# Attention with a k sum and a two-layer FFN on 8 cores: products with the k sum read its PSUM bank, and three stages change places

**Trace summary.** How to read it: one execution, slowest core, us unless ns; L and a number is a source line. 1 busy time by engine, 2 the same in 40 slices (tenths; PEclk the granted TensorE clock), 3 DMA queues, 4 the chain that set the end, 5 groups by cost and what they waited for, 6 DMA issues and landing times.

```text
span 85.9 us, 1130 instructions; the slowest of 8 cores (77.2 to 85.9 us)
## 1 busy us (share of the span) xinstructions
PE 80.6 (94%) x382; PEld 68.1 (79%) x382; DVE 55.3 (64%) x115; ACT 41.8 (49%) x62; POOL 44.5 (52%) x64
## 2 busy tenths in 40 slices
PE   6999999999999999999999999999999999999800
PEld 6978456666888999887798888888889999999700
DVE  0000499976997699779488898877776049444460
ACT  5000014434969889937654786988550001732220
POOL 2000068998789035003552468198419999843320
PEclk9999998888888888888888888888888888888886
DMA  1989999998300985900000000000002998025111
GB/s 21 281 214 321 341 240 290 360 214 287 152 0 8 126 118 74 169 1 4 0 0 0 0 8 0 0 4 0 0 0 40 172 168 121 0 95 210 61 61 61
DMA packets 4854, 9.07 MB, mean 106 GB/s; under 512 B 368, under 2 KB 3056, under 8 KB 4848
## 3 DMA queue, kind: packets, MB, share of 16 engines
q1 hardware_dynamic: 2736, 6.90, 26.3%
q0 software_dynamic: 2112, 2.10, 17.2%
HBM read 5.85 MB, written 1.05 MB: 80 GB/s over the span
## 4 chain that ended last, share of the span: by engine, by line
PE 91%; issue 2%; DVE 2%; POOL 1%; POOLq 1%; DVEq 0%
PE ps L255 86%; PE ps L319 3%; PE ps L348 2%; POOLq L35 1%; POOL rstd L826 1%; DVE stats L701 1%; DVE xs L699 1%; DVE xs L709 0%; POOL shift L831 0%; DVE mv L703 0%; DVEq L698 0%
## 5 line engine op out<-in xcount | busy, mean ns | idle before, releaser
L255 PE MATMUL ps<-w2q,h_hi 128*128 128x256 f32 x64 | 17.1, 305 | 0.0
L255 PE MATMUL ps<-w2q,h_lo 128*128 128x256 f32 x64 | 17.1, 305 | 0.0
L760 POOL TENSOR_TENSOR qk_pre<-qk_pre,qk_max 128x512 f32<-128x512 f32 x8 | 9.3, 1171 | 11.6 <-DVE qk_max L585 11.6
L255 PEld LDWEIGHTS ps<-w2q,h_lo 128*128 128x128 f32 x64 | 14.1, 220 | 0.0
L255 PEld LDWEIGHTS ps<-w2q,h_hi 128*128 128x128 f32 x64 | 14.1, 220 | 0.0
L793 POOL TENSOR_TENSOR h_lo<-qk_pre,h_hi 128x512 fp32r<-128x512 f32 x8 | 11.2, 1803 | 3.3 <-ACT qk_pre L528 3.3
L580 DVE TENSOR_TENSOR qk_pre<-ps,rest_sb 128x512 f32<-128x512 f32 x8 | 5.5, 685 | 11.1 <-PE ps L255 11.1
L462 ACT ACTIVATE qk_exp<-qk_pre 128x512 f32<-128x512 f32 x8 | 5.0, 631 | 15.2 <-POOL qk_pre L760 15.2
L255 PE MATMUL ps<-x_hi,w1q 128*128 128x512 f32 x32 | 11.1, 444 | 0.0
L533 ACT ACTIVATE xs<-xs,shift,rstd 128x256 f32<-128x256 f32 x7 | 4.2, 601 | 13.6 <-POOL shift L831 13.6
L255 PE MATMUL ps<-x_lo,w1q 128*128 128x512 f32 x32 | 10.8, 433 | 0.0
(11 more groups left out here) (82 smaller groups left out, 144.5 us busy)
## 6 DMA issues: line engine op xcount, KB each, us to landing
w<-w_t SPq DMA_DIRECT2D x4, 512.0 KB, 12.4
xs<-bo_b_rows POOLq DMA_DIRECT2D x4, 512.0 KB, 6.0
xs<-x SPq DMA_DIRECT2D x2, 512.0 KB, 11.7
xt_second<-x_second SPq DMA_DIRECT2D x1, 512.0 KB, 7.0
wvo<-wvo_t SPq DMA_DIRECT2D x1, 512.0 KB, 12.6
out<-xs SPq DMA_DIRECT2D x1, 512.0 KB, 3.0
out<-xs SPq DMA_DIRECT2D x4, 128.0 KB, 1.9
lead_sb<-lead_second SPq DMA_DIRECT2D x1, 384.0 KB, 5.1
```

The lines of the kernel that those rows point to most:

```text
L255: return nc.tensor.matmul(dst, lhs, rhs, start=start, stop=stop)
L760: nc.gpsimd.tensor_tensor(heads(qk_pre[:, j, :]), heads(qk_pre[:, j, :]), qk_max[:, j, :].unsqueeze(2).to_broadcast([P, 2 * HEADS, HD]), A ...
```

**Timings so far.**

| what | value |
|---|---|
| time, median of 2 runs | 88.53 us (88.41 to 88.66) |
| profiled execution: its own time, span of its slowest core | 87.73 us, 85.9 us |
| cores 0 and 1: span, granted clock | 77.2 and 77.4 us, 0.984 and 0.986 |
| cores 2 to 7: span, granted clock | 85.2 to 85.9 us, 0.822 to 0.840 |
| busy on core 4: PE, DVE, ACT, POOL | 80.6 (94%), 55.3 (64%), 41.8 (49%), 44.5 (52%) us |
| copy of a k sum (ACT L491), one | 0.37 us |
| bias and mask of kv (DVE L624 twice, L627), one batch | 0.61 and 0.42 us |
| product of q with the k sum (DVE L593), one batch | 1.22 us |

**Computes.**

```python
# x: (16, 512, 256), 16 heads of 16, FFN width 1024
q, k, v = proj(Wq, bq), proj(Wk, bk), proj(Wv, bv)
q_kern = exp(q - q.max(-1)); k_kern = exp(k - k.max(-1))
kv = einsum('bhsd,bhse->bhde', k_kern, v)
k_sum = k_kern.sum(axis=2)
denom = einsum('bhqd,bhd->bhq', q_kern, k_sum) + 1e-06
y = einsum('bhqd,bhde->bhqe', q_kern, kv) / denom[..., None]
x = layernorm(x + (y @ Wo.T + bo))
quant = lambda W: clip(round(W / (mean(abs(W)) + 1e-5)), -1, 1)
h = relu(x @ quant(W1).T + b1)
x = layernorm(x + h @ quant(W2).T + b2)
```

**Patch.** The product of q with the k sum reads the sum from its PSUM bank instead of from a copy in SBUF. ScalarE then multiplies the sum with the bias of v (two activations per batch), and VectorE adds that to kv in one operation where it had two. TensorE does m of batch 0 ahead of the transposes of its q, and kv of batch 1 behind both output products of batch 0; the sum of W2 comes behind the transposes. An output product goes through both row tiles with the first half of m, then with the second half. ScalarE rounds W1 behind the copies of batch 0, and its copies of batch 1 alternate. On VectorE the finish of kv moves behind the next product with the k sum (batch 0) and behind the second residual (batch 1).

```diff
@@ -293,7 +293,8 @@
             def kv_product(b):
 
                 pe.wait_ge(gt_ready, b + 1)
-                pe.wait_ge(ksum_ready, b + 1)
+
+                pe.wait_ge(bv_k_sum, ND * b + ND)
 
                 if b == 1:
                     pe.wait_ge(w_scaled, 1)
@@ -322,12 +323,13 @@
 
             def o_product(b, t):
 
-                for j in (2 * t, 2 * t + 1):
-                    for c in range(ND):
-                        pe.wait_ge(m_ready, ND * b + c + 1)
-                        pe.wait_ge(qt_ready, ND * b + c + 1)
-                        last = mm(ps[:, O[b][t], (j % 2) * D:(j % 2 + 1) * D],
-                                  q_t[b][:, c, j * P:(j + 1) * P], m[b][:, c, :], c == 0, c == ND - 1)
+                for c in range(ND):
+                    pe.wait_ge(m_ready, ND * b + c + 1)
+                    pe.wait_ge(qt_ready, ND * b + c + 1)
+                    for j in (2 * t, 2 * t + 1):
+
+                        last = mm(ps[:, O[b][t], (j % 2) * D:(j % 2 + 1) * D], q_t[b][:, c, j * P:(j + 1) * P],
+                                  m[b][:, c, :], c == 0 and j % 2 == 0, c == ND - 1 and j % 2 == 1)
                 last.then_inc(o_done, 1)
 
             def second_weight_total():
@@ -428,12 +430,12 @@
             k_total(1)
             kv_product(0)
             g_half(1, 1)
+            m_product(0)
+            q_transpose(0)
             second_weight_total()
-            q_transpose(0)
-            m_product(0)
-            kv_product(1)
             o_product(0, 0)
             o_product(0, 1)
+            kv_product(1)
             q_transpose(1)
             m_product(1)
             o_product(1, 0)
@@ -483,26 +485,26 @@
                 act.wait_ge(w_rounded, 2 * i + half + 1)
                 nc.scalar.activation(w_part(wq, i, half), w_part(w, i, half), ACT.Sign, bias=rounder[:, 1:2]).then_inc(w_quant, 1)
 
-            def k_sum_out(b):
-                act.wait_ge(ksum_done, b + 1)
-                if b == 1:
-
-                    act.wait_ge(w_scaled, 1)
-                nc.scalar.copy(k_sum[b][:, :], ps[:, KV[b], 0:D]).then_inc(ksum_ready, 1)
+            def bv_times_k_sum(b):
+                act.wait_ge(s_w["consts"], 16)
+
+                act.wait_ge(q_times_ksum, b + 1)
+                for h in range(ND):
+                    d = slice(h * P, (h + 1) * P)
+                    nc.scalar.activation(bv_sum[b][:, d], ps[:, KV[b], d], ACT.Identity,
+                                         scale=bv_col[:, h:h + 1]).then_inc(bv_k_sum, 1)
 
             def gt_out(b):
                 act.wait_ge(g_done, ND * b + ND)
                 nc.scalar.copy(gt[b][:, :, :], halves(ps[:, G[b], :])).then_inc(gt_ready, 1)
 
-            def m_out(b):
-                for h in range(ND):
-                    act.wait_ge(m_done, ND * b + h + 1)
-                    nc.scalar.copy(m[b][:, h, :], ps[:, M[b][h], 0:D]).then_inc(m_ready, 1)
-
-            def qt_out(b):
-                for c in range(ND):
-                    act.wait_ge(qt_done, ND * b + c + 1)
-                    nc.scalar.copy(q_t[b][:, c, :], ps[:, QT[b][c], :]).then_inc(qt_ready, 1)
+            def m_out(b, h):
+                act.wait_ge(m_done, ND * b + h + 1)
+                nc.scalar.copy(m[b][:, h, :], ps[:, M[b][h], 0:D]).then_inc(m_ready, 1)
+
+            def qt_out(b, c):
+                act.wait_ge(qt_done, ND * b + c + 1)
+                nc.scalar.copy(q_t[b][:, c, :], ps[:, QT[b][c], :]).then_inc(qt_ready, 1)
 
             def normalise1(b):
 
@@ -537,23 +539,26 @@
                 exp_tile(0, j)
             exp_tile(1, 0)
             exp_tile(1, 1)
-            k_sum_out(0)
             exp_tile(1, 2)
+            bv_times_k_sum(0)
+            exp_tile(1, 3)
             sums(0)
-            exp_tile(1, 3)
             gt_out(0)
             sums(1)
-            k_sum_out(1)
+            bv_times_k_sum(1)
+            gt_out(1)
+            for h in range(ND):
+                m_out(0, h)
+            for c in range(ND):
+                qt_out(0, c)
             w_round(0, 0)
             w_clip(0, 0)
-            gt_out(1)
-            qt_out(0)
-            m_out(0)
             w_round(0, 1)
             w_clip(0, 1)
+            for c in range(ND):
+                qt_out(1, c)
+                m_out(1, c)
             w_round(1, 0)
-            qt_out(1)
-            m_out(1)
             w_clip(1, 0)
             x1_high(0)
             w_round(1, 1)
@@ -589,9 +594,9 @@
                 qk_top(b, j)
 
             def q_by_k_sum(b):
-                dve.wait_ge(ksum_ready, b + 1)
+                dve.wait_ge(ksum_done, b + 1)
                 nc.vector.tensor_tensor(qk_sum[:, :, :], qk_exp[b][:, :, 0:D],
-                                        k_sum[b][:, :].unsqueeze(1).to_broadcast([P, NJ, D]),
+                                        ps[:, KV[b], 0:D].unsqueeze(1).to_broadcast([P, NJ, D]),
                                         ALU.mult).then_inc(q_times_ksum, 1)
 
             def denominators(b):
@@ -617,13 +622,11 @@
             def kv_finish(b):
 
                 dve.wait_ge(kv_done, b + 1)
+                dve.wait_ge(bv_k_sum, ND * b + ND)
+                nc.vector.tensor_tensor(kv_raw[b][:, :], ps[:, KV[b], D:2 * D], bv_sum[b][:, :], ALU.add).then_inc(kv_biased, 1)
                 if b == 0:
                     dve.wait_ge(s_w["consts"], 16)
-                for h in range(ND):
-                    d = slice(h * P, (h + 1) * P)
-                    nc.vector.scalar_tensor_tensor(kv_raw[b][:, d], k_sum[b][:, d], bv_col[:, h:h + 1],
-                                                   ps[:, KV[b], D + h * P:D + (h + 1) * P], ALU.mult, ALU.add).then_inc(kv_biased, 1)
-                dve.wait_ge(kv_biased, ND * b + ND)
+                dve.wait_ge(kv_biased, b + 1)
                 nc.vector.tensor_tensor(heads(kv_t[b][:, :]), heads(kv_raw[b][:, :]),
                                         mask.unsqueeze(2).to_broadcast([P, HEADS, HD]), ALU.mult).then_inc(kv_ready, 1)
 
@@ -719,16 +722,16 @@
             den_reciprocals(0)
             q_normalise(0)
             weight_scale(0)
+            q_by_k_sum(1)
             kv_finish(0)
-            q_by_k_sum(1)
             denominators(1)
             den_reciprocals(1)
             weight_scale(1)
             q_normalise(1)
-            kv_finish(1)
             residual1(0, 0)
             statistics1(0, 0)
             residual1(0, 1)
+            kv_finish(1)
             statistics1(0, 1)
             normalise1(0, 0)
             normalise1(0, 1)
@@ -845,8 +848,8 @@
             k_over_tiles(0, 1)
             qk_less_top(0, 3)
             k_over_tiles(0, 2)
+            k_over_tiles(0, 3)
             qk_less_top(1, 0)
-            k_over_tiles(0, 3)
             qk_less_top(1, 1)
             qk_less_top(1, 2)
             qk_less_top(1, 3)
```

More of the change, by code:

```diff
@@ L82, in attention_ffn_block @@
         gt = per_batch("gt", [P, ND, D])
-        k_sum = per_batch("k_sum", [P, D])
+        bv_sum = per_batch("bv_sum", [P, D])
         kv_raw = per_batch("kv_raw", [P, D])
@@ L150, in attention_ffn_block @@
         ksum_done = sem("ksum_done")
-        ksum_ready = sem("ksum_ready")
+        bv_k_sum = sem("bv_k_sum")
         g_done = sem("g_done")
```

**Forecast.** The prediction took TensorE on the throttled, last-ending core as the bound. Its terms, 0.3 + 0.1 - 0.1 = +0.3 us, were cut to +0.2 us, giving 88.7 us, range 87.9 to 89.5, with 0.86 for within 2%.

**Outcome.** Change in run time: +0.5%.

The kernel takes 88.83 us after the change (median of 30 runs, 88.22 to 89.60) against 88.32 us before (27 runs, 87.67 to 88.66): a ratio of 1.005, with a 95% interval of 1.0026 to 1.0075. It is slower by half a per cent, a small and real loss. The profiled execution took 88.64 us. The experiments ran on another chip, which granted the kernel before full clock on 204 of 232 cores, so cores of one granted clock are compared there and not medians of mixed executions.

What follows compares the result with a forecast made beforehand.

Steps and rivals of the forecast that it cites:

- What bounds the kernel: TensorE on throttled core 4, busy 5.00 of every 5.00 us; copies and additions taken off other engines counted as 0.
- The wait for the copies of q ahead of batch 0's output products: TensorE, batch 0: with kv of batch 1 moved behind, the first output product waits about 0.3 us for copies of q.
- The wait at the transposes of x1: Finish of kv of batch 1 between residual and statistics on VectorE delays normalised rows 0.5 to 1 us; 0.1 us counted.
- The gap ahead of batch 1's output products: TensorE weight loads: the 0.41 us gap may go as products start with m's first half; about 0.1 us gained.
- The sum: Two new waits less one gap, 0.3 + 0.1 - 0.1 = +0.3 us, cut to +0.2 us.
- the cut: Reduction of the summed loss from +0.3 to +0.2 us, since waits overlap with queued products.
- That the cores at full clock don't matter: Cores 0 and 1 at full clock end at 77.2 and 77.4 us, so what they gain moves nothing.

**Why the prediction held, and which of its steps did not.**

- **The time.** The forecast was 88.7 us with a small loss, and 88.83 us was measured, slower by a ratio of 1.005. That the figures lie 0.1 us apart is partly luck: the forecast was +0.2 us on a start of 88.53 us (two runs), where the kernel before takes 88.32 us (27 runs), and the loss was 0.51 us. A start 0.2 us too high made up for most of a loss 0.3 us too small. The main cause of the loss is the order on TensorE: kv of batch 1 no longer stands between m of batch 0 and the output products of batch 0, and two waits that it covered or made short are open. On throttled cores (granted clock 0.81) the stretch from the first product of G to the first hidden product grew from 24.93 to 25.44 us, by 0.51 us, and everything behind it took 37.48 us in both. With kv alone put back ahead of the output products, both waits were gone in the traces at full clock (14.29 us against 15.00 us with the full change, from the second half of batch 1's G to the first hidden product), and on another chip throttled cores took 86.22 us (16 cores) against 86.20 us before the change (26 cores) and 86.72 us with the full change (4 cores). No throttled core was traced with kv put back.
- **What bounds the kernel.** The claim was that work taken off ScalarE and VectorE is worth nothing on a throttled core, since PE (TensorE) is never free. It held: with the bank reads and the single addition alone, in the old order on TensorE, throttled cores took 86.08 us (12 cores) against 86.15 us of the kernel before. The product of q with the k sum took 1.20 us out of PSUM, against 1.22 us out of SBUF. The Trainium skill, page "VectorE: DVE Perf Modes", section "Why PSUM operands drop a tier", says that a PSUM operand caps a VectorE operation in fp32 at 1x. Here the read out of PSUM was no slower than the one out of SBUF, by the two times above.
- **The wait for the copies of q ahead of batch 0's output products, forecast at 0.3 us.** It held. The sum of W2 and the output products grew by 0.25 + 0.07 = 0.32 us. At full clock the trace of the changed kernel names the copy of q as the releaser of the first output product, after 0.21 us of idle PE.
- **The wait at the transposes of x1 for rows normalised 0.5 to 1 us later, forecast at 0.1 us.** This step failed in its place. The transposes of x1 did not wait on throttled cores: 2.22 us from the output product to them before and after, and counted from the first product of G the first normalised rows came 0.23 us later. The late finish of kv struck earlier, at m of batch 1, whose weights waited 0.20 us for the masked kv. The time from the transposes of q to m grew by 0.10 us. With kv of batch 1 put between the two output products and its finish ahead of the second residual, this wait vanished (1.05 us again at the same clock).
- **The gap ahead of batch 1's output products, forecast to vanish for a gain of 0.1 us.** This step failed. The weight load still waits 0.41 us for the copy of m, as before: the output product began with the first half of m before the change too, and that copy cannot begin earlier. The start of the products came 0.12 us later after the start of m, because m's own weights were no longer loaded ahead. At full clock the gap did shrink, from 1.17 to 1.06 us between m and its output product, once kv was put back or between; with the full change it was 1.16 us.
- **The sum.** +0.3 + 0.1 - 0.1 was cut to +0.2 us; the stages show 0.32 + 0.10 + 0.12 - 0.03 = +0.51 us. The loss was 0.3 us larger than forecast. The waits did not overlap with queued work as the cut assumed, and a gap booked as a gain of 0.1 us was a loss of 0.12 us.
- **That the cores at full clock don't matter.** True of the chip that was forecast for, where the cores at full clock end at some 78 us and the others at some 86 us. On the second chip, where the kernel before had full clock on 204 of 232 cores, it is false. There the kernel before took 79.83 us and the change 85.12 us (median of six runs each), mostly because 32 of its 48 cores had a mean clock of 0.88 to 0.90 (the traced ones fell to 0.81 at some 35 us), which none of the 232 cores of the kernel before had. Cores that stayed at full clock were also slower, 77.89 us against 76.90 us. The stretch up to the first hidden product didn't cause this: from the first product of G it takes 22.01 us after and 21.97 us before, as a wait ahead of the second half of G got shorter while the two new waits opened. The first layer did, from its first product to the first of the second layer 15.98 us before and 17.55 us after (at 0.81 it takes 18.35 us in both). With the bank reads alone it took 15.97 us on cores at full clock, and with the new order alone 17.54 us, so the order makes this loss and not the read. In the trace of a full-clock core the chain there leaves PE and runs over ScalarE's rounding of W2, now late behind that of W1, to GpSimd's product with W2, which waits 2.70 us for it (0.35 us on a full-clock core before the change), to the rstd (the reciprocal deviation of layer norm 1) queued behind, and on to VectorE:

```profile
39.01 1.16 ACT w2q L486
...
40.30 1.05 POOL b1w_two L812
...
42.16 0.67 POOL rstd L791
```

  With kv put back the first layer still takes 17.55 us, so this loss is not kv's. That within the new order it is the place of the rounding was read from the chain and not tried.

**What to carry to other kernels.**

Before a stage is moved off a saturated engine's list, ask what its time was hiding: here 1.07 us of kv products covered the copies of q, and their early place gave the finish of kv 3.3 us of slack (done at 36.02 us, needed at 39.34 us). The move cost the waits that came up, 0.51 us. Measure such a loss by starts of stages on cores of one granted clock; busy time shows 0.10 us of the 0.51 us. And read a tuned order at every clock that the chip grants: the first layer takes 18.35 us at 0.81 in both orders, and 15.98 or 17.55 us at 1.00.

**What the runs showed of the hardware that was not expected.**

- The granted clock depends on the order of the program. On one chip, cores with a mean clock of 0.88 to 0.90, which in every traced case means a fall from 1.00 to 0.81 at 34 to 37 us: 32 of 48 cores with the full change, 42 of 64 with kv between the output products, 18 of 56 with the order alone, 12 of 144 with kv put ahead (none of these was traced), none of 104 with the bank reads alone, and none of 232 before. The three kernels that fall often all have the wait of some 0.3 us ahead of the output products. Whether that wait or something else in the order lets the clock fall is open; no run took it apart.
- The clock goes by pairs of cores. In the profile after the change on the first chip, cores 4 and 5 kept 0.999 and 0.985 while cores 6 and 7 of the same die were at 0.833 and 0.825. In all 112 executions listed for both chips the two cores of a pair (0 and 1, 2 and 3, 4 and 5, 6 and 7) lie in the same range of clock, and in 78 of the 224 dies the two pairs lie in different ones. The Trainium skill, page "TensorE: Matmul & The Clock Gate", section "Seeing it yourself", describes a peak-current limiter that takes a whole die to 13/16 of 2.4 GHz. The level agrees with the traces, 0.81; that the whole die goes together doesn't, as the pairs show, and here the measurement decides.
